# Attention scores with the other sign, and a new order of loads and first products, in a four-layer graph network

## What was changed

The combined weights `g0`, `v0`, `v23` and the attention's row terms are negated once at the start, so that all scores have the other sign. VectorE adds a positive mask and takes the minimum. The leaky step is Prelu with scale 0.2 and slope 5, its bias 0.2 times the row's term; the exponential has scale -1 and reads its bias from the 1025th column, so the negation of that column is gone. In `att2` one small VectorE instruction for each graph (`s1_minus`) goes. W_1 and W_2 get a semaphore of their own; the first two adjacency chunks are no longer issued ahead of the weights; more of the other weights go through SyncE's queue. `q_hi` of the first graph no longer waits for `v23`. The assumed landing times, the ranks and the price of VectorE in the scheduler are other numbers, as is the count of the products that keep TensorE at work, so the queues' order changes throughout.

```diff
-MASKED = -9.0e15
-LOWEST = -3.0e38
+MASKED = 9.0e15
+HIGHEST = 3.0e38
...
         loads_a = [(raw["W0"][:], p0["W"]), (raw["a_12"][:], p0["a_12"]), (raw["a_1"][:], p0["a_1"]), (raw["a_2"][:], p0["a_2"])]
+        loads_v = [(w_vals[:, 0, 0:D], p0["W_2"]), (w0_1[:], p0["W_1"])]
         loads_b = [
-            (w_vals[:, 0, 0:D], p0["W_2"]), (w0_1[:], p0["W_1"]), (raw["W2"][:], p2["W"]), (raw["W3"][:], p3["W_w"]),
+            (raw["W2"][:], p2["W"]), (raw["W3"][:], p3["W_w"]),
...
-        WARM_GAP, WARM_SHARE, WARM_COST = 1.5, 0.7, 0.08
-        HEAD_START = (1057, 263, 391, 115, 172, 157, 85, 75)
-        SETUP_LEAD = 1304.0
-        DVE_PRICE = 0.36
+        WARM_GAP, WARM_SHARE, WARM_COST = 1.5, 0.7, 0.113
+        HEAD_START = (682, 38, 110, -228, -157, -260, -186, 463)
+        SETUP_LEAD = 659.0
+        DVE_PRICE = 0.13
...
-                    step("q_hi", k, h, after=[("q", k, h), ("setup_out", "v0"), ("setup_out", "v23")])
+                    step("q_hi", k, h, after=[("q", k, h), ("setup_out", "v0")] + [("setup_out", "v23"), ("setup_out", "W3")] * (k == 1))
...
-        LANDED = {("setup", "W0T"): 5.5, ("load_adj", 0, 0): 2.5, ("load_adj", 0, 2): 8.0}
-        LANDED |= {name: 13.0 for name in needs if name[0].startswith("setup") and name[1] in ("bias", "W3", "W2T", "w_hh", "w_ih", "weight")}
-        EARLY = [("load_x", 0, h) for h in range(H)] + [("load_adj", 0, c) for c in range(2)]
+        LANDED = {("setup", "W0T"): 6.5, **{("load_adj", 0, c): 7.0 for c in range(PARTS)}}
+        LANDED |= {name: 24.0 for name in needs if name[0].startswith("setup") and name[1] in ("bias", "W3", "W2T", "w_hh", "w_ih", "weight")}
+        EARLY = [("load_x", 0, h) for h in range(H)]
...
-            free = {"PE": 3.0, "DVE": 1.0, "ACT": 9.0, "POOL": 3.0, "SP": 0.7}
+            free = {"PE": 3.0, "DVE": 1.0, "ACT": 6.5, "POOL": 3.0, "SP": 0.7}
...
             def do_vals(k, L, g):
-                if k < 2 and g == 0:
-                    pe.wait_ge(loaded_b, 16 * len(loads_b))
+                if k < 2:
+                    pe.wait_ge(*((loaded_v, 16 * len(loads_v)) if L == "att0" else (loaded_b, 16 * len(loads_b))))
...
-            for dst, src in loads_b[0::2]:
+            for dst, src in loads_b[0::3]:
...
-                act.activation(p, p, ACT.Prelu, bias=s1_col[k][:, t:t + 1], alpha=ALPHA).then_inc(*act_s.done("leaky_row", k, L, t))
-                act.wait_ge(*act_s.last())
-                act.activation(shift_by[k][:, t:t + 1], top_of(k, L, t), ACT.Copy, scale=-1.0).then_inc(*signal("leaky", k, L, t))
+                act.activation(p, p, ACT.Prelu, bias=s1_col[k][:, t:t + 1], scale=ALPHA, alpha=1.0 / ALPHA).then_inc(*signal("leaky", k, L, t))
...
-                act.activation(p, p, ACT.Exp, bias=shift_by[k][:, t:t + 1]).then_inc(*signal("probs", k, L, t))
+                act.activation(p, p, ACT.Exp, bias=shift_by[k][:, t:t + 1] if L == "att2" else top_of(k, L, t), scale=-1.0).then_inc(*signal("probs", k, L, t))
...
                 if what == "g0":
-                    m = split(g0[0][:], g0[1][:], got[:, 0:P])
+                    dve.tensor_scalar(g0[0][:], got[:, 0:P], -1.0, None, ALU.mult).then_inc(*dve_s.done("split", *name))
+                    dve.wait_ge(*dve_s.last())
+                    m = dve.scalar_tensor_tensor(g0[1][:], got[:, 0:P], -1.0, g0[0][:].bitcast(F32), ALU.mult, ALU.subtract)
...
-                dve.tensor_tensor_reduce(scores_of(k, L, t), logit.rearrange("p b n -> p (b n)"), mask[k][:, t, :], 1.0, LOWEST,
-                                         ALU.add, ALU.max, top_of(k, L, t)).then_inc(*signal("best", k, L, t))
+                dve.tensor_tensor_reduce(scores_of(k, L, t), logit.rearrange("p b n -> p (b n)"), mask[k][:, t, :], 1.0, HIGHEST,
+                                         ALU.add, ALU.min, top_of(k, L, t)).then_inc(*signal("best", k, L, t))
...
-            for dst, src in loads_b[1::2]:
-                sp.dma_start(dst, src).then_inc(loaded_b, 16)
+            for dst, src in loads_v:
+                sp.dma_start(dst, src).then_inc(loaded_v, 16)
+            for i, (dst, src) in enumerate(loads_b):
+                if i % 3:
+                    sp.dma_start(dst, src).then_inc(loaded_b, 16)
```

More of the change, by code:

```diff
@@ L128, in build @@
         s1_col = [sb(f"s1_col{k}", [P, T]) for k in SLOTS] * PAIRS
-        s1_minus = [sb(f"s1_minus{k}", [P, T]) for k in SLOTS] * PAIRS
         shift_by = [sb(f"shift_by{k}", [P, T]) for k in SLOTS] * PAIRS
@@ L153, in build @@
         ident_ready = steps("ident_ready")
-        loaded_a, loaded_b = sem("loaded_a"), sem("loaded_b")
+        loaded_a, loaded_v, loaded_b = sem("loaded_a"), sem("loaded_v"), sem("loaded_b")
         x_in = [[sem(f"x_in{k}_{h}") for h in range(H)] for k in SLOTS] * PAIRS
@@ L211, in build @@
             "vals": {"PE": 0.45}, "vals_out": {"ACT": 0.36, "DVE": 0.34}, "s1": {"DVE": 0.42}, "own": {"PE": 0.9}, "own_out": {"ACT": 0.52, "DVE": 0.6},
-            "s2": {"PE": 0.65}, "logits": {"PE": 1.48}, "best": {"DVE": 1.18}, "less": {"DVE": 0.22}, "leaky": {"ACT": 1.32}, "probs": {"ACT": 1.05},
+            "s2": {"PE": 0.65}, "logits": {"PE": 1.48}, "best": {"DVE": 1.18}, "less": {"DVE": 0.22}, "leaky": {"ACT": 1.18}, "probs": {"ACT": 1.05},
             "pturn": {"PE": 0.37}, "keep": {"ACT": 0.5, "DVE": 0.61}, "weigh": {"PE": 0.9}, "mixed": {"DVE": 0.6},
@@ L328, in list_gru_steps @@
                             step("gate_out", k, l, h, g, after=[("gate", k, l, h, g)] + [("gather", k, l, i, PARTS - 1) for i in range(H)]
-                                 + [("setup_out", "wg_in", i) for i in range(GRU_LAYERS)])
+                                 + [("setup_out", "wg_in", i) for i in range(GRU_LAYERS)] + [("setup_out", "w_hh", i) for i in range(3)])
                     step("r_n", k, l, h, after=[("gate_out", k, l, h, 0), ("gate_out", k, l, h, 2)])
@@ L770, in q_hi @@
                     act.wait_ge(*made("setup_out", "v0"))
+                if k == 1:
                     act.wait_ge(*made("setup_out", "v23"))
+                    act.wait_ge(*made("setup_out", "W3"))
                 act.activation(half_of(part_hi[k], h), bank_of(k, "q", h), ACT.Identity, bias=v0_s2[:]).then_inc(*signal("q_hi", k, h))
@@ L819, in gate_out @@
                         act.wait_ge(*made("setup_out", "wg_in", i))
+                    for i in range(3):
+                        act.wait_ge(*made("setup_out", "w_hh", i))
                 if g < 2:
@@ L871, in setup_out @@
                 if what == "g0":
-                    m = split(g0[0][:], g0[1][:], got[:, 0:P])
+                    dve.tensor_scalar(g0[0][:], got[:, 0:P], -1.0, None, ALU.mult).then_inc(*dve_s.done("split", *name))
+                    dve.wait_ge(*dve_s.last())
+                    m = dve.scalar_tensor_tensor(g0[1][:], got[:, 0:P], -1.0, g0[0][:].bitcast(F32), ALU.mult, ALU.subtract)
                 if what == "v0":
-                    dve.tensor_copy(w_vals[:, 0, D:CW], got[:, 0:2]).then_inc(*dve_s.done("w_s", 0))
-                    m = dve.tensor_copy(v0_s2[:], got[:, 1:2])
+                    dve.tensor_scalar(w_vals[:, 0, D:CW], got[:, 0:2], -1.0, None, ALU.mult).then_inc(*dve_s.done("w_s", 0))
+                    m = dve.tensor_scalar(v0_s2[:], got[:, 1:2], -1.0, None, ALU.mult)
                 if what == "v23":
-                    dve.tensor_copy(w_vals[:, 1:3, D:CW], got[:, 0:4].rearrange("p (l c) -> p l c", c=2)).then_inc(*dve_s.done("w_s", 1))
+                    dve.tensor_scalar(w_vals[:, 1:3, D:CW], got[:, 0:4].rearrange("p (l c) -> p l c", c=2), -1.0, None, ALU.mult).then_inc(*dve_s.done("w_s", 1))
                     dve.memset(bias3[:, VW:CW], 0.0).then_inc(*dve_s.done("bias_s2"))
-                    m = dve.tensor_scalar(bias3[:, D:VW], got[:, 4:5], raw["aib"][:, 0:1], raw["ajb"][:, 0:1], ALU.add, ALU.add)
+                    dve.tensor_scalar(bias3[:, D:VW], got[:, 4:5], raw["aib"][:, 0:1], raw["ajb"][:, 0:1], ALU.add, ALU.add).then_inc(*dve_s.done("bias_s1"))
+                    dve.wait_ge(*dve_s.last())
+                    m = dve.tensor_scalar(bias3[:, D:VW], bias3[:, D:VW], -1.0, None, ALU.mult)
                 if what == "w_hh":
@@ L963, in s1 @@
                     dve.wait_ge(*made("vals_out", k, L, g))
-                dve.tensor_copy(s1_col[k][:], vals[k][:, :, D]).then_inc(*dve_s.done("s1_col", k, L))
+                dve.tensor_scalar(s1_col[k][:], vals[k][:, :, D], 1.0 if L == "att2" else ALPHA, None, ALU.mult).then_inc(*dve_s.done("s1_col", k, L))
                 dve.wait_ge(*dve_s.last())
-                if L == "att2":
-                    dve.tensor_scalar(s1_minus[k][:], s1_col[k][:], -1.0, None, ALU.mult).then_inc(*dve_s.done("s1_minus", k, L))
                 dve.memset(vals[k][:, :, D:VW], 1.0).then_inc(*signal("s1", k, L))
@@ L988, in do_less @@
                 at = slice(t, t + 1)
-                dve.scalar_tensor_tensor(shift_by[k][:, at], s1_minus[k][:, at], top_of(k, L, t), s1_col[k][:, at],
```

(3 more changed lines are left out.)

## The computation

```python
# att0
logits = jnp.swapaxes(Ax, 1, 2) + Ay + A_xy
e = jax.nn.leaky_relu(logits, negative_slope=ALPHA)      # ALPHA = 0.2
e = jnp.where(adj > 0, e, NEG_INF)
attention = jax.nn.softmax(e, axis=-1)
h_out = jnp.matmul(feat, W_1) + jnp.matmul(jnp.matmul(attention, feat), W_2)
# att2
e = (Wh @ a1)[:, :, None] + (Wh @ a2)[:, None, :]
attention = jax.nn.softmax(jnp.where(adj > 0, e, NEG_BIG), axis=-1)
# att3
e = Wh1 + jnp.swapaxes(Wh2, 1, 2)
e = jnp.where(e >= 0, e, ALPHA * e)
attention = jax.nn.softmax(jnp.where(adj > 0, e, NEG_INF), axis=2)
h_hat = jnp.einsum('bnm,bmf->bnf', attention, Wh)
```

## Where the time went without the edit

| | before |
|---|---|
| time, median of 3 runs | 1197.04 us (1195.72 to 1197.95) |
| the profiled execution's own time, its span | 1195.69 us, 1193.9 us |
| TensorE products busy | 1136.0 us, 95% of the span |
| VectorE busy | 926.7 us, 78% |
| ScalarE busy | 829.2 us, 69% |
| GpSimd busy | 494.1 us, 41% |
| chain of waits: TensorE, VectorE, ScalarE, issue, GpSimd | 66%, 10%, 6%, 5%, 4% |
| mean granted TensorE clock | 0.995 |

### One profiled run, no edit

How to read it: one execution, slowest core, us unless ns; L and a number is a source line. 1 busy time by engine, 2 the same in 40 slices (tenths; PEclk the granted TensorE clock), 3 DMA queues, 4 the chain that set the end, 5 groups by cost and what they waited for, 6 DMA issues and landing times.

```text
span 1193.9 us, 22874 instructions
## 1 busy us (share of the span) xinstructions
PE 1136.0 (95%) x8000; PEld 1018.5 (85%) x8000; DVE 926.7 (78%) x2248; ACT 829.2 (69%) x1312; POOL 494.1 (41%) x252
## 2 busy tenths in 40 slices
PE   7999999999999999989999999999999999999997
PEld 6787898889878988978898888789988998878987
DVE  5976697877668989866687776779998676668886
ACT  1766586676457987856676675567997874457897
POOL 5840014980010499991105960011599990001000
PEclk9999999999999999999999999999999999999999
DMA  9100300100312001000300101230011000000001
GB/s 304 52 1 1 142 1 1 36 1 2 141 49 94 2 19 54 1 2 1 142 1 1 37 1 40 103 139 4 1 37 36 1 2 1 1 1 1 1 2 36
DMA packets 30222, 44.53 MB, mean 37 GB/s; under 512 B 3360, under 2 KB 21920, under 8 KB 30112
## 3 DMA queue, kind: packets, MB, share of 16 engines
q1 hardware_dynamic: 27696, 42.48, 10.0%
q10 hardware_dynamic: 2416, 0.59, 0.2%
HBM read 38.87 MB, written 4.19 MB: 36 GB/s over the span
## 4 chain that ended last, share of the span: by engine, by line
PE 66%; DVE 10%; ACT 6%; issue 5%; POOL 4%; DVEq 0%; ACTq 0%; POOLq 0%
PE psum L678 21%; PE psum L695 13%; PE psum L551 9%; PE psum L556 7%; PE psum L558 6%; PE psum L557 6%; PE psum L628 3%; DVE scores L982 3%; POOL mask L1109 2%; ACT scores L790 2%; POOL edges L1114 2%; ACT scores L797 1%; ACT turned L803 1%; DVE stats L907 1%; DVE turned L996 1%
## 5 line engine op out<-in xcount | busy, mean ns | idle before, releaser
L678 PE MATMUL psum<-vals,turned 128*128 128x129 f32 x3072 | 422.7, 283 | 17.0 <-DVE turned L996 7.5
L678 PEld LDWEIGHTS psum<-vals,turned 128*128 128x128 f32 x3072 | 372.5, 192 | 24.6 <-DVE turned L996 9.2
L982 DVE CUSTOM_DVE_ANT_0 scores<-psum,mask 128x1024 f32<-128x1024 f32 x192 | 233.5, 1217 | 33.5 <-PE psum L551 19.9
L1101 POOL TENSOR_SCALAR rstd<-mean_var 128x4 f32<-128x4 f32 x64 | 14.1, 221 | 515.3 <-DVE mean_var L913 495.5
L797 ACT ACTIVATE scores<-scores,shift_by 128x1024 f32<-128x1024 f32 x192 | 218.8, 1144 | 6.2 <-DVE shift_by L989 4.9
L1109 POOL TENSOR_SCALAR mask<-adj_in 128x1024 bf16<-128x1024 int32 x55 | 204.2, 3714 | 39.2 <-DVE scores L982 35.1
L1114 POOL TENSOR_SCALAR edges<-adj_in 128x1024 fp32r<-128x1024 int32 x53 | 194.9, 3697 | 2.0 <-DVE mask L894 1.5
L551 PE MATMUL psum<-ident_r,scores_r 128*128 128x128 f32 x1536 | 187.5, 253 | 7.5 <-ACT scores L797 6.1
L803 ACT ACTIVATE turned<-psum 128x512 f32<-128x512 f32 x270 | 155.2, 590 | 48.1 <-PE psum L551 46.6
L551 PEld LDWEIGHTS psum<-ident_r,scores_r 128*128 128x128 f32 x1536 | 155.4, 140 | 17.3 <-ACT scores L797 7.4
L790 ACT ACTIVATE scores<-scores,s_col 128x1025 f32<-128x1025 f32 x128 | 146.6, 1145 | 32.8 <-DVE scores L982 28.6
(11 more groups left out here) (142 smaller groups left out, 1956.0 us busy)
## 6 DMA issues: line engine op xcount, KB each, us to landing
adj_in<-in_adj SPq DMA_DIRECT2D x32, 1024.0 KB, 9.0
xs<-in_x SPq DMA_DIRECT2D x16, 256.0 KB, 3.2
out_x<-h_nat SPq DMA_DIRECT2D x16, 256.0 KB, 2.4
raw_w_hh<-in_L_gnn_w_hh SPq DMA_DIRECT2D x1, 192.0 KB, 7.8
raw_w_ih<-in_L_gnn_w_ih ACTq DMA_DIRECT2D x1, 192.0 KB, 8.0
raw_weight<-in_L_gnn_weight SPq DMA_DIRECT2D x1, 192.0 KB, 7.9
raw_W<-in_L_gnn_W ACTq DMA_DIRECT2D x2, 64.0 KB, 6.0
w_vals<-in_L_gnn_W ACTq DMA_DIRECT2D x2, 64.0 KB, 9.1
```

The lines of the kernel that those rows point to most:

```text
L678: m = pe.matmul(acc(k, L, t), tile_of(turned_of(k, L, t), i), vals[k][:, i, 0:VW], start=t % 2 == 0 and i == 0, stop=i == T - 1, skip_grou ...
L982: dve.tensor_tensor_reduce(scores_of(k, L, t), logit.rearrange("p b n -> p (b n)"), mask[k][:, t, :], 1.0, LOWEST, ALU.add, ALU.max, top_o ...
```

## A guess before measuring

TensorE was taken to bound the kernel, busy 1136.0 of 1193.9 us. Gains of 3 (middle), 3 (tail) and 6 us (start) sum to 12 us, 1% of 1197, giving 1185 us, range 1173 to 1200.

## Measured

New time over old: 0.9883, so faster.

The changed kernel took 1183.03 us (median of four executions, 1181.88 to 1184.26) against 1197.49 us before; the ratio is 0.9883, 95% interval 0.9867 to 0.9899: 14 us, 1.2% faster. The profiled execution took 1181.88 us, its span is 1180.1 us.

A forecast was written before the change was run, and what follows sets the result against it.

The forecast's parts named there:

- 3 us from the negations in the middle of the run: ScalarE, middle of the run: of about 30 us freed by 128 removed negations, most lying beside TensorE, 3 us gained.
- 3 us from them in the tail: After 1100 us, last graph's tiles one after another: some 16 negations of 0.2 us, with latency behind them, give 3 us.
- 6 us from the start: At the start, GRU's weight products go later, W_1 and W_2 on their own semaphore: 6 counted of about 9 us.
- The fear for adjacency: At the start: VectorE full from 30 to 40 us, first adjacency chunks landing after weights; 6 of 9 us counted.
- No product removed: On TensorE: the change removes no product, so only part of its 58 us idle and waits on others can be won.
- The rival, a worse interleaving by 20 us: All queues: new ranks reorder them and starve TensorE by 20 us, saving eaten, 1205 us; chance of slower 0.14.

## Afterwards

### Why the prediction was right, and where its reasons were not

The forecast was 1185 us, 12 us below before, made of 3 us from the negations in the middle of the run, 3 us from them in the tail and 6 us from the start. Measured were 1183.03 us, 14 us below. The cause is two parts, each undone alone: with the loads issued as before the changed kernel took 1188.18 us, so the new issue of the loads is worth 5 to 6 us; with the negation's instruction put back it took 1191.11 us, so the removed negations are worth 8 to 9 us, but these only in the new order of the queues. All combinations that ran, as ratios to the kernel before. The sign is new where the scores are negated and ScalarE needs no negation; "old path on ScalarE" is the new sign with that instruction of 0.2 us for each tile put back:

| order of the queues | sign | loads | ratio | interval |
|---|---|---|---|---|
| old | new | old | 1.0007 | 0.9992 to 1.0021 |
| new | old path on ScalarE | old | 0.9996 | 0.9986 to 1.0007 |
| old | new | new | 0.9957 | 0.9941 to 0.9974 |
| new | old path on ScalarE | new | 0.9959 | 0.9944 to 0.9974 |
| new | new | old | 0.9936 | 0.9921 to 0.9951 |
| new | new | new | 0.9883 | 0.9867 to 0.9899 |

The old order with the old path and the new loads was not run, so the worth of the negations in the old order is known with the old loads alone.

- **The loads: right in size, wrong in cause, and so in part luck.** The forecast put 6 us on the new place of the first products and on a semaphore of their own for W_1 and W_2. With the old loads under the new order the logits began at 31.14 us, where they began at 32.24 before, and the new order with the old path and the old loads gained nothing (0.9996). What did it is that loads which TensorE waits for were issued or landed earlier, now that two adjacency chunks of 1 MB no longer went ahead of them on SyncE's queue (weights of 64 KB on that queue landed in 3.5 to 3.9 us in place of 9.2). In the old order it is the weights: the first weight product starts at 6.45 us in place of 10.93, the logits at 28.72 in place of 31.43, and the time falls by 0.5%. In the new order it is the second graph's x: SyncE issues it at 9.24 us in place of 14.16, VectorE's statistics of it start at 13.29 in place of 18.91, and TensorE's next product, which needs a copy that stands behind them on VectorE, starts 5.62 us earlier. The logits then start at 25.49 us in place of 31.14. This part is worth 0.4 to 0.5% in both orders, and the lead of 5.3 us at 90 us was still there at the end. The new semaphore and the other division of the weights between the queues were changed in the same runs, so the share of the adjacency alone is argued and not shown. Of the semaphore the traces show no gain: the first product that reads W_2 waits for ScalarE and not for the weights, with the old loads too.
- **The fear for adjacency was not borne out.** The forecast cut its gain because the first chunks land later and VectorE is full at 30 us. VectorE is still full there (10.00 of 10 us), but with the loads in the new order of issue that full stretch begins earlier: from 20 to 25 us VectorE was busy 4.44 of 5 us, 3.11 before.
- **The negations: right in size, missing its condition.** 6 us were forecast. In the new order putting them back cost 8 us, 1191.11 against 1183.03 us: by the two traces 4.2 us spread over the first 1107 us (3 were forecast) and 5.1 us in the last 70 (3 were forecast), of which 2.5 went with a fall of the granted clock. In the old order the same removal gave nothing, 1.0007. The forecast counted the ScalarE time saved as a gain by itself and did not say that it hangs on the order of the queues. In the old order ScalarE waited 25 us longer for TensorE's transposes and for VectorE, and where GpSimd makes masks and edges (busy 61 of 62 us from 200 us) a shorter ScalarE pass releases nothing: the lead that it had won by then, 1.1 us in one such stretch and 0.6 in another, was lost there.
- **No product removed: not quite.** The forecast said that no product of TensorE goes. 71 went, all of those that only keep it at work. The kernel before with 62 fewer of these took 1196.69 us, ratio 1.0000, so in the old order they are worth nothing.
- **The clock took part of it.** With the sign alone, in the old order and with the old loads, the mean granted clock of ten executions was 0.9905, against 0.9946 in 36 of the kernel before: 10 us more at the lower level. At the 0.3 us for each such us that the kernel before shows (below), an estimate, that is 3 us lost. With the negations put back in the new order the clock was 0.989 against 0.992, about 2 of the 8 us by the same estimate. That the two go together is shown for the kernel before; that the clock is the cause, and that the same price holds in the other kernels, is not.
- **The rival, a worse interleaving by 20 us, did not come.** The new order with the old path on ScalarE and the old loads measured 0.9996. Nor did the order help by itself. Why the new order lets the shorter path through is not shown; that the old one loses it in two stretches that GpSimd paces is. Which of the scheduler's new numbers matters was not tried.

One reading of the traces was wrong: by 100 us TensorE had idled more in the changed kernel than before, and the start's gain was taken for lost. Two kernels with different orders have done different work by 100 us, and their idle time there can't be compared; with the order held fixed the gain was there at every product.

### What to carry to other kernels

When a change mixes an instruction taken away, loads moved and a new order of the queues, test each with the others old and new: here the shorter ScalarE path was worth 0 in one order and 0.6 to 0.8% in the other. Put the loads that the first products need ahead of the large ones, and follow in the timeline what each early product waits for, through the other engines' queues: here it was a weight in one order and the next graph's x in the other; a lead won at the start stays where one engine is busy to the end. To compare traces, hold the order fixed and take the difference in start product by product: it shows at which microsecond a gain is made or lost.

### What the runs showed of the hardware

Much of the spread between executions of one and the same kernel goes with the granted clock. Of 36 executions of the kernel before, the eleven with a mean clock of 0.997 took 1193.5 to 1196.0 us, the four with 0.991 took 1199.2 to 1199.6 us. The lower clock is 14 us more at the lower level (0.006 of 1197 us, twice, since the level is half), and it goes with some 4.6 us: 0.3 us for each. The Trainium skill ("TensorE: Matmul & The Clock Gate", "Terms") prices time at the lower clock with half of itself; these executions show less. Other kernels do not all follow: four executions of the changed kernel with the old loads, with clocks from 0.989 to 0.993, lie within 0.8 us.

With the negation put back, the granted clock fell from the upper level (2.4 GHz) to the lower (1.2 GHz) at 1112 us. In the 10 us before, TensorE was busy 6.51 us; in the changed kernel it was busy 6.52 us over the same products, 4.2 us earlier, and the clock stayed up. In the new order it also fell there with the negation put back and the old loads, and not with the old loads alone: two traces with the instruction, two without. What TensorE did before does not tell them apart, so the cause stays open. The lower clock went with 2.5 us in both pairs.

With 2 MB of adjacency ahead on SyncE's queue, loads of 0.5 KB on ScalarE's queue took 7.8 us to land in the kernel before and 8.3 in the changed kernel with the old loads; in the changed kernel they took 3.8. The weights are also divided otherwise between the two queues there, so the adjacency alone is not shown to be the cause.

A separate instruction for a single column costs ScalarE 0.203 us where a pass over 1025 columns costs 1.15: reading the bias from the pass's own last column took the instruction away without making either pass longer.
